# First router's centred rows made by matrix products from centred weights, in a four-block kernel on eight cores

## The chip, the cores and the metric

The kernel runs on all 8 cores of one Trainium2 chip. Each core computes its own 256 of the 2,048 rows and no core talks to another. The metric is the device time in microseconds of the slowest core, and a verdict of faster or slower means a difference of over 2%.

## The reference

Four residual blocks in float32 on x (4 x 512 rows of 128) and a context ctx (4 x 32 rows of 128):

```python
x = x + cross_attention(layernorm(x), ctx, ctx)      # 16 heads of 8; out @ Wo + bo
x = x + moe(layernorm(x))                            # 8 experts, top 2: softmax(x @ Wg + bg), x @ We[e] + be[e]
x = x + memory_block(ctx, layernorm(x))              # shifts rows, 4-tap strided convolution
x = x + moe_swiglu(layernorm(x))                     # 8 experts, top 2, hidden 176: (silu(x w1) * (x w3)) @ w2
```

What matters here is the seam between the first block and the second. The attention block ends in x1 = x + attn @ Wo + bo. The first router needs the rows of x1 less their mean, transposed, as the stationary operand of its products: with c(.) for "less its row mean", logits = (c(x1) @ Wg) * rstd + bg.

## The kernel before

A core holds two tiles of 128 rows, TAIL (index 1) and HEAD (index 0); every loop over them goes `for t in ORDER`, TAIL first. All engines have a program written out by hand, in order, with semaphores between them. There is no scheduler: what stands first in an engine's list runs first.

Products with large weights are made in three passes of the faster format float32r. A matrix is split in a high part (a rounded copy, `..._p[hi]`) and a low part (matrix less high part, `..._p[lo]`), and `three_passes` adds hi x hi, lo x hi and hi x lo. Products in plain float32 appear in the trace as two passes each; a transpose is one pass. The high parts of the weights are made by ScalarE (`high_part`) and VectorE. The low parts of w1, w3 and w2 are made by transfer: ScalarE writes the negated weights to `w_lo` (`negate`, two pieces for each matrix), then GpSimd issues a DMA from memory that adds the weights' exact values on top (lines 317 to 322). ffn0, the first experts' weights with the router's, has its low part from VectorE (first piece, L586) and GpSimd (second piece, L314).

The stages, in the order of TensorE's list:

- 15 products on an idle operand (`keep_clock`), then keys, transposes of the normalised x, queries, maxima.
- `scores(c)` for four groups of heads c, with `less_maxima(c)` (L745) subtracting the transposed maxima; ScalarE takes the exponentials (L372). `values(c, t)` (L772) multiplies the probabilities with V for each c, TAIL and HEAD in turn.
- `start_output(t)`: the bias bo by a product of a matrix of ones with a row tile (L767), then x by the identity (L768), both into `ps_o[t]`. VectorE divides by the sum (rden L596, attn L598), TensorE transposes attn (L786), ScalarE copies it to `aT` (L379), and aT x Wo closes `ps_o[t]` (L789).
- First layernorm statistics on VectorE out of `ps_o` (bn L447, mean_var L451), `centre` (L455) writes the centred rows, TensorE transposes them (L799), ScalarE writes the high part (L341), VectorE the low part (`x_low`, L473), then copies x1 out (L616). GpSimd makes rstd (L293) from var_eps (L459). TensorE fills the waits with 6 and 3 idle products (L707).
- First router on VectorE (`route(0)`, L482 to L522): logits, two largest, exponentials on ScalarE, `scaled`, `gate`, `weight`. TensorE does the experts (`experts(t, half)`) meanwhile. VectorE mixes experts 0 to 3 (`mix`, L629), ScalarE weighs experts 4 to 7 (L394), TensorE adds them up.
- Third and fourth block: statistics again, convolution, second router, then `first(c)` for 11 chunks with w1 and w3 and `second(c)` with w2. `first(0)` waits for the landing of w1's and w3's low parts; the loop from c = 6 on is preceded by waits for w2's parts. GpSimd makes the low part of each hidden chunk (L327).

Of the kernel before, what the change touches and what calls it, by code (L numbers as in the profile page):

```python
# [14 lines left out]
def block_program(nc, x_rows, key_pack, bias_rows, attn_pack, ffn0_pack, be, conv_pack, ctx_rows, w13_pack, w2_pack, out):  # L15
    f32 = mybir.dt.float32
    f32r = mybir.dt.float32r
    ALU = mybir.AluOpType
# [46 lines left out]
    SPLIT = 8  # L65
    ROUND_LAG = 2
# [4 lines left out]
    with es:  # L71
# [6 lines left out]
        def flat(v):  # L78
# [28 lines left out]
        bv, bo, conv_b = [rows[:, D * i:D * i + D] for i in range(3)]  # L107
        bg = rows[:, 3 * D:3 * D + E]
        attn_in = sb("attn_in", [P, 2 * D])
        Wv, Wo = [attn_in[:, D * i:D * i + D] for i in range(2)]  # L110
# [35 lines left out]
        xc = [sb(f"xc{k}", [P, TILES, D]) for k in range(2)]  # L146
# [18 lines left out]
        scaled, weight = sb("scaled", [P, TILES, E]), sb("weight", [P, TILES, E])  # L165
# [19 lines left out]
        ps_pv, ps_aT, ps_o = {HEAD: bank[2], TAIL: bank[3]}, {HEAD: bank[6], TAIL: bank[7]}, {HEAD: bank[4], TAIL: bank[5]}  # L185
        ps_xT = {HEAD: bank[0], TAIL: bank[1]}
        ps_bg = bank[3]
        ps_logits = [bank[2], bank[4]]
        ps_experts = {HEAD: [bank[4], bank[5]], TAIL: [bank[6], bank[7]]}
        ps_gate0T, ps_mix = bank[3], {HEAD: bank[0], TAIL: bank[1]}  # L190
        ps_convZ, ps_moved = bank[6], {HEAD: bank[3], TAIL: bank[2]}
# [15 lines left out]
        w1_negated, w3_negated, w2_negated = sem("w1_negated"), sem("w3_negated"), sem("w2_negated")  # L207
# [14 lines left out]
        centred = [sem(f"centred{k}") for k in range(2)]  # L222

        ffn0_hi_late, ffn0_lo, w1_hi, w1_lo, w3_hi, w3_lo = (sem(s) for s in (
            "ffn0_hi_late_s", "ffn0_lo_s", "w1_hi_s", "w1_lo_s", "w3_hi_s", "w3_lo_s"))
# [54 lines left out]
        def _(pool):  # L280
# [8 lines left out]
            def deviation(k):  # L289

                for n, at in enumerate([slice(t, t + 1) for t in ORDER] if k in BY_TILE else [slice(0, TILES)]):
# [20 lines left out]
                               ).then_inc(K_all_lo_ready, 1)  # L312
            pool.wait_ge(ffn0_hi_late, 1)
# [7 lines left out]
            pool.wait_ge(w2_negated, 2)  # L321
            pool.dma_start(w2_p[lo][:, :], w2_pack[:, 0:P * SPLIT], accum_op=ALU.add).then_inc(w2_lo, 16)
            deviation(2)
            deviation(3)
            for c in range(SPLIT):
                pool.wait_ge(hidden_hi, c + 1)
                pool.tensor_tensor(hidden_p[lo][:, c, :], hidden[:, c, :], hidden_p[hi][:, c, :].bitcast(f32), ALU.subtract  # L327
                                   ).then_inc(hidden_lo, 1)

        @block.scalar  # L330
        def _(act):
# [6 lines left out]
            def x_high(k):  # L338
                for t in ORDER:
                    act.wait_ge(xT_psum[k], turn(t))  # L340
                    act.activation(xT_p[k][hi][:, cols(t)], ps_xT[t][:, 0:P], ACT.Copy).then_inc(xT_hi[k], 1)  # L341
# [47 lines left out]

            act.wait_ge(weight_ready, 1)  # L390
            for t in ORDER:
                act.wait_ge(expert_psum, 2 * turn(t))
# [16 lines left out]
            high_part(w2_p, w2_in, slice(0, P * SPLIT), w2_hi)  # L409
# [22 lines left out]
        def _(dve):  # L432
# [20 lines left out]
            def centre(layer, v, t):  # L453

                dve.tensor_scalar(xc[layer][:, t, :], v, mean_var[:, NORM[layer], t, 0:1], None, ALU.subtract  # L455
                                  ).then_inc(centred[layer], 1)
# [13 lines left out]
            def x_low(k):  # L470
                for t in ORDER:
                    dve.wait_ge(xT_hi[k], turn(t))
                    dve.tensor_tensor(xT_p[k][lo][:, cols(t)], ps_xT[t][:, 0:P], xT_p[k][hi][:, cols(t)].bitcast(f32),  # L473
# [5 lines left out]
            def route(k):  # L479
# [33 lines left out]
                n = step(dve.reciprocal(inv[k][:, :], total[k][:, :]))  # L513
                if k == 0:

                    after(chosen)
                    m = step(dve.tensor_tensor(scaled[:, :, :], picked[k][:, :, :], bc(rstd[:, NORM[k], :]), ALU.mult))
                    after(n)
                    dve.tensor_tensor(gate[k][:, :, :], picked[k][:, :, :], bc(inv[k][:, :]), ALU.mult).then_inc(gate_ready[k], 1)
                    after(m)  # L520
                    dve.tensor_tensor(weight[:, :, :], scaled[:, :, :], bc(inv[k][:, :]), ALU.mult).then_inc(weight_ready, 1)  # L521
                    return  # L522
                after(n)
# [51 lines left out]
            for t in ORDER:  # L575
# [8 lines left out]
            n = step(dve.tensor_copy(ffn0_p[hi][:, PIECES0[0]], ffn0_in[:, PIECES0[0]]))  # L584
            after(n)
            dve.tensor_tensor(ffn0_p[lo][:, PIECES0[0]], ffn0_in[:, PIECES0[0]], ffn0_p[hi][:, PIECES0[0]].bitcast(f32),  # L586
                              ALU.subtract).then_inc(ffn0_lo, 1)
            for v in (gate0T[:, :], gate1T[:, :].bitcast(f32)):
                dve.memset(v, 0.0).then_inc(gateT_zeroed, 1)
            dve.tensor_copy(expert_rows[:, :, :], expert_mask[:, :].unsqueeze(2).broadcast_to([P, E, UNITS])  # L590
                            ).then_inc(expert_rows_ready, 1)

# [8 lines left out]
            for t in ORDER:  # L601
                dve.wait_ge(o_psum, turn(t))
                made[t] = moments(1, ps_o[t][:, 0:D], t)
                if t == TAIL:
                    done[t] = variance(1, t, made[t])
            for t in ORDER:
# [402 lines left out]
```

## Time and profile before

| | |
|---|---|
| median of 3 runs | 45.57 us (45.45 to 46.97) |
| profiled execution, device time | 45.52 us |
| its span, slowest core (core 5) | 43.7 us; the other cores 43.0 to 43.6 |
| busy: TensorE, VectorE, ScalarE, GpSimd | 39.3, 30.8, 26.8, 17.1 us |
| granted TensorE clock, all cores | 1.000 |
| transfers | 5.53 MB, of which 1.97 MB are GpSimd's accumulates |

The span is from the first to the last instruction; the 1.8 us between it and the device time lie around it. Times below are microseconds from the start of the span. Busy shares are averages over stages with quite different limits, so they say little about one edit; what counts is which wait ends last in the stage of the edit.

### The profile page before, as it was taken

How to read it: one execution, taken by the hardware profiler on the slowest of the kernel's cores; microseconds unless marked ns; L12 is line 12 of the kernel's file. 1: busy time of each engine (PE TensorE's matmuls, PEld its weight loads, DVE VectorE, ACT ScalarE, POOL GpSimd, SP SyncE). 2: the span in 40 equal slices, each digit the busy share in tenths (PEclk: the TensorE clock that was granted, in tenths of full speed). 3: DMA queues.
4: the chain of work that ended last, by engine and by line, in shares of the span. 5: the costliest groups of instructions: out<-in, count | busy, mean ns of one | idle time of the engine just before them, and what ended most of it. 6: DMA issues, size and time to landing. Idle time of an engine off the chain costs nothing.

```text
span 43.7 us, 850 instructions; the slowest of 8 cores (43.0 to 43.7 us)
## 1 busy us (share of the span) xinstructions
PE 39.3 (90%) x268; PEld 35.7 (82%) x268; DVE 30.8 (71%) x133; ACT 26.8 (61%) x68; POOL 17.1 (39%) x33
## 2 busy tenths in 40 slices
PE   0999998999999999999999998999999999999600
PEld 0999895979998879878997984999999999989200
DVE  2878584999053778999987698795379999983000
ACT  3950556045963959659992994459757898830300
POOL 4772609000092029944023455000006999970000
PEclk9999999999999999999999999999999999999999
DMA  0296879999998510009899999990000000000011
GB/s 0 68 206 139 113 263 240 290 299 314 300 316 300 229 38 0 0 5 144 178 211 211 216 196 214 217 202 11 0 7 0 15 0 0 0 0 0 0 54 66
DMA packets 1798, 5.53 MB, mean 127 GB/s; under 512 B 225, under 2 KB 770, under 8 KB 1794
## 3 DMA queue, kind: packets, MB, share of 16 engines
q1 hardware_dynamic: 1360, 3.52, 29.5%
q0 software_dynamic: 432, 1.97, 23.4%
q8 instruction: 2, 0.03, 0.3%
q14 instruction: 2, 0.02, 0.1%
q10 hardware_dynamic: 2, 0.00, 0.0%
HBM read 5.35 MB, written 0.13 MB: 125 GB/s over the span
## 4 chain that ended last, share of the span: by engine, by line
PE 65%; DVE 22%; issue 3%; ACT 2%; POOL 1%; DVEq 0%
PE bank L697 10%; PE bank L707 10%; PE bank L701 9%; PE bank L698 9%; DVE mixed L629 5%; PE bank L772 4%; DVE bn L447 3%; PE bank L919 3%; DVE xc L455 2%; PE bank L727 2%; PE bank L745 2%; PE bank L718 2%; PE bank L799 1%; DVE x L635 1%; DVE xn L467 1%
## 5 line engine op out<-in xcount | busy, mean ns | idle before, releaser
L327 POOL TENSOR_TENSOR hidden_lo<-hidden,hidden_hi 128x256 fp32r<-128x256 f32 x8 | 5.8, 740 | 6.4 <-ACT hidden_hi L427 6.2
L707 PE MATMUL bank<-idle_operand 128*128 128x256 f32 x31 | 7.2, 380 | 1.2 <-DVE idle_operand L532 1.2
L293 POOL TENSOR_TENSOR rstd<-var_eps,minus_half 128x1 f32<-128x1 f32 (+1 forms) x7 | 4.0, 572 | 8.3 <-DVE var_eps L459 8.3
L707 PEld LDWEIGHTS bank<-idle_operand 128*128 128x128 f32 x31 | 6.0, 270 | 1.2 <-DVE idle_operand L532 1.2
L697 PE MATMUL bank<-x1T_hi,w_hi 128*128 128x256 f32 x22 | 6.5, 294 | 0.0
L701 PE MATMUL bank<-x1T_lo,w_hi 128*128 128x256 f32 x22 | 6.3, 285 | 0.0
L698 PE MATMUL bank<-x1T_hi,w_lo 128*128 128x256 f32 x22 | 6.2, 281 | 0.0
L676 DVE TENSOR_TENSOR gated<-bank,silu_h 128x256 f32<-128x256 f32 x11 | 4.5, 420 | 1.0 <-ACT silu_h L417 0.6
L682 DVE TENSOR_TENSOR hidden<-bank,gated 128x256 f32<-128x256 f32 x11 | 4.5, 416 | 0.7 <-PE bank L935 0.7
L697 PEld LDWEIGHTS bank<-x1T_hi,w_hi 128*128 128x128 f32 x22 | 4.1, 188 | 0.1
L336 ACT ACTIVATE w_lo<-w_in 128x768 fp32r<-128x768 f32 (+2 forms) x6 | 4.2, 732 | 0.0
L701 PEld LDWEIGHTS bank<-x1T_lo,w_hi 128*128 128x128 f32 x22 | 4.1, 188 | 0.0
L698 PEld LDWEIGHTS bank<-x1T_hi,w_lo 128*128 128x128 f32 x22 | 4.1, 188 | 0.0
L427 ACT ACTIVATE hidden_hi<-hidden 128x256 fp32r<-128x256 f32 x8 | 3.4, 419 | 1.3 <-DVE hidden L682 1.3
L417 ACT ACTIVATE silu_h<-bank 128x256 f32<-128x256 f32 x11 | 4.0, 368 | 0.0
L333 ACT ACTIVATE w_hi<-w_in 128x768 fp32r<-128x768 f32 (+2 forms) x5 | 3.9, 830 | 0.0
L314 POOL TENSOR_TENSOR ffn_lo<-ffn_in,ffn_hi 128x528 fp32r<-128x528 f32 x1 | 1.3, 1314 | 4.4 <-ACT ffn_hi L333 4.4
L394 ACT ACTIVATE weighted<-bank,weight 128x128 f32<-128x128 f32 x8 | 2.2, 356 | 0.5 <-DVE weight L521 0.5
L697 PE MATMUL bank<-hidden_hi,w_hi 128*128 128x256 f32 x8 | 2.3, 293 | 0.0
L701 PE MATMUL bank<-hidden_lo,w_hi 128*128 128x256 f32 x8 | 2.2, 281 | 0.0
L698 PE MATMUL bank<-hidden_hi,w_lo 128*128 128x256 f32 x8 | 2.2, 280 | 0.0
L835 PE MATMUL bank<-weighted,diagonals 128*128 128x128 f32 x16 | 2.1, 275 | 0.0
(175 smaller groups left out, 102.1 us busy)
## 6 DMA issues: line engine op xcount, KB each, us to landing
w_in<-w_pack SPq DMA_DIRECT2D x3, 704.0 KB, 10.5
w_lo<-w_pack POOLq DMA_DIRECT2D x2, 704.0 KB, 9.0
ffn_in<-ffn_pack SPq DMA_DIRECT2D x1, 520.0 KB, 6.6
w_lo<-w_pack POOLq DMA_DIRECT2D x1, 512.0 KB, 11.1
conv_w<-conv_pack SPq DMA_DIRECT2D x1, 256.0 KB, 11.0
keys_in<-key_pack SPq DMA_DIRECT2D x1, 145.0 KB, 3.3
x<-x_rows SPq DMA_DIRECT2D x1, 128.0 KB, 2.5
attn_in<-attn_pack SPq DMA_DIRECT2D x1, 128.0 KB, 3.1
```

Of the source, the lines that this page charges most:

```text
L293: pool.tensor_tensor(rstd[:, k, at], var_eps[:, k, at], minus_half[:, at], ALU.pow).then_inc(rstd_ready[k], 1)
L327: pool.tensor_tensor(hidden_p[lo][:, c, :], hidden[:, c, :], hidden_p[hi][:, c, :].bitcast(f32), ALU.subtract).then_inc(hidden_lo, 1)
L333: act.activation(part[hi][:, at], whole[:, at], ACT.Copy).then_inc(ready, 1)
L336: act.activation(low[:, at], whole[:, at], ACT.Copy, scale=-1.0).then_inc(ready, 1)
L417: act.activation(silu_h[:, c, :], h_bank(c, 0), ACT.Silu).then_inc(silu_ready, 1)
L427: act.activation(hidden_p[hi][:, c - ROUND_LAG, :], hidden[:, c - ROUND_LAG, :], ACT.Copy).then_inc(hidden_hi, 1)
L676: dve.tensor_tensor(gated[:, c, :], h_bank(c, 1), silu_h[:, c, :], ALU.mult).then_inc(gated_ready, 1)
L682: dve.tensor_tensor(hidden[:, c, :], ps_gate, gated[:, c, :], ALU.mult).then_inc(hidden_ready, 1)
L697: pe.matmul(o, lhs[hi], rhs[hi], start=start, stop=False)
L698: pe.matmul(o, lhs[lo], rhs[hi], start=False, stop=False)
L701: return pe.matmul(o, lhs[hi], rhs[lo], start=False, stop=stop)
L707: pe.matmul(free_bank[:, 0:S], idle_operand[:, 0:P], idle_operand[:, :], start=True, stop=True)
```

## The change

- bo comes as 128 equal rows in the attention pack (192 KB instead of 128 KB) and leaves the row of biases.
- GpSimd adds x and bo (`x_bo`), and TensorE starts both outputs with one product ident x x_bo each, placed ahead of `less_maxima(0)`. The products with ones are gone.
- VectorE makes bo and Wo less their row means and, with the mean of x, `xc_bo` = x - mean(x) + centred bo. TensorE forms the transposed centred rows of x1 as xc_bo x ident (`start_centred`) plus centred Wo x aT (`end_centred`). The centring of HEAD and TAIL on VectorE and its two transposes go.
- Values run TAIL first for all c, then HEAD. Of the nine idle products one stays. The first pass of the first experts stands between the router's high and low products.
- ScalarE copies x1 (VectorE did). Its list around that point is reordered, w3's second negation goes behind the exponentials.
- Router: `scaled` is dropped; each tile's weight is one operation on picked, inv and rstd with its own semaphore count, ahead of `gate`.
- w2's low part: no negation and no transfer; GpSimd subtracts, in two pieces, ahead of the hidden chunks; ScalarE makes w2's high part in two pieces. The low part of ffn0's first piece moves from VectorE to GpSimd.
- PSUM banks are reassigned to fit.

```diff
 # GpSimd
+            pool.wait_ge(ld_x, 16)
+            pool.wait_ge(ld_attn, 16)
+            pool.tensor_tensor(x_bo[:, :, :], x[:, :, :], bo_all[:, :].unsqueeze(1).broadcast_to([P, TILES, D]), ALU.add
+                               ).then_inc(x_bo_ready, 1)
+            pool.wait_ge(ffn0_hi_early, 1)
+            pool.tensor_tensor(ffn0_p[lo][:, PIECES0[0]], ffn0_in[:, PIECES0[0]], ffn0_p[hi][:, PIECES0[0]].bitcast(f32),
+                               ALU.subtract).then_inc(ffn0_lo, 1)
...
-            pool.wait_ge(w2_negated, 2)
-            pool.dma_start(w2_p[lo][:, :], w2_pack[:, 0:P * SPLIT], accum_op=ALU.add).then_inc(w2_lo, 16)
             deviation(2)
             deviation(3)
+            for n, at in enumerate(PIECES2):
+                pool.wait_ge(w2_hi, n + 1)
+                pool.tensor_tensor(w2_p[lo][:, at], w2_in[:, at], w2_p[hi][:, at].bitcast(f32), ALU.subtract).then_inc(w2_lo, 1)
 # ScalarE
+            x_high(0)
             negate(w1_p[lo], w13_in[:, 0, :], PIECES[1], w1_negated)
+            act.wait_ge(var_ready[1], 1)
+            for t in ORDER:
+                act.activation(x1[:, t, :], ps_o[t][:, 0:D], ACT.Copy).then_inc(x1_ready, 1)
             act.wait_ge(ld_w3, 16)
+            negate(w3_p[lo], w13_in[:, 1, :], PIECES[0], w3_negated)
+            exponentials(0)
             negate(w3_p[lo], w13_in[:, 1, :], PIECES[1], w3_negated)
-            x_high(0)
-            negate(w3_p[lo], w13_in[:, 1, :], PIECES[0], w3_negated)
-            act.wait_ge(ld_w2, 16)
-            negate(w2_p[lo], w2_in, slice(P * SPLIT // 2, P * SPLIT), w2_negated)
-            exponentials(0)
-            negate(w2_p[lo], w2_in, slice(0, P * SPLIT // 2), w2_negated)
 # VectorE, router
-                    m = step(dve.tensor_tensor(scaled[:, :, :], picked[k][:, :, :], bc(rstd[:, NORM[k], :]), ALU.mult))
+                    for t in ORDER:
+                        dve.scalar_tensor_tensor(weight[:, t, :], picked[k][:, t, :], inv[k][:, t:t + 1],
+                                                 rstd[:, NORM[k], t:t + 1].broadcast_to([P, E]), ALU.mult, ALU.mult
+                                                 ).then_inc(weight_ready, 1)
 # VectorE, ahead of the division by the sums
+            def without_mean(out, whole, i):
+                dve.scalar_tensor_tensor(out, sums[:, i:i + 1].broadcast_to([P, D]), -1.0 / D, whole, ALU.mult, ALU.add
+                                         ).then_inc(centred_inputs, 1)
+            dve.tensor_reduce(sums[:, 0:1], bo_all[:, :], AX.X, ALU.add)
+            n = step(dve.tensor_reduce(sums[:, 1:2], Wo, AX.X, ALU.add))
+            without_mean(bo_centred[:, :], bo_all[:, :], 0)
+            without_mean(Wo_centred[:, :], Wo, 1)
+            for t in ORDER:
+                dve.scalar_tensor_tensor(xc_bo[:, t, :], x[:, t, :], mean_var[:, 0, t, 0:1], bo_centred[:, :],
+                                         ALU.subtract, ALU.add).then_inc(centred_inputs, 1)
 # VectorE, statistics of x1
             for t in ORDER:
                 dve.wait_ge(o_psum, turn(t))
-                made[t] = moments(1, ps_o[t][:, 0:D], t)
...
+                done[t] = variance(1, t, moments(1, ps_o[t][:, 0:D], t))
+            after(done[HEAD])
             offset(1, slice(0, TILES))
+            x_low(0)
             dve.wait_ge(bg_psum, 1)
 # TensorE
+            def start_output(t):
+                pe.matmul(ps_o[t][:, 0:D], ident, x_bo[:, t, :], start=True, stop=False)
+            def start_centred(t):
+                pe.wait_ge(centred_inputs, 2 + turn(t))
+                pe.matmul(ps_xT[0][t][:, 0:P], xc_bo[:, t, :], ident, start=True, stop=False)
+            pe.wait_ge(x_bo_ready, 1)
+            for t in ORDER:
+                start_output(t)
             pe.wait_ge(head_rows_ready, 1)
             pe.wait_ge(maxT_ready, TILES)
             less_maxima(0)
...
             for c in range(NC4):
                 pe.wait_ge(probs_ready, c + 1)
-                for t in ORDER:
-                    values(c, t)
+                values(c, TAIL)
+            for c in range(NC4):
+                values(c, HEAD)
...
+            def end_centred(t):
+                pe.wait_ge(aT_ready, turn(t))
+                pe.matmul(ps_xT[0][t][:, 0:P], Wo_centred[:, :], aT[:, t, :], start=False, stop=True).then_inc(xT_psum[0], 1)
+            attention_transposed(TAIL)
+            start_centred(TAIL)
+            start_centred(HEAD)
+            attention_transposed(HEAD)
+            end_output(TAIL)
+            end_centred(TAIL)
+            end_output(HEAD)
+            end_centred(HEAD)
...
-            keep_clock(bank[7], 6)
-            transposed(0, xc[0], centred[0])
-            keep_clock(bank[7], 3)
+            keep_clock(bank[2], 1)
```

## Rows read from the trace of the kernel before

**Rows 1.** Page, the chain that ended last, shares of the span by engine

```profile
PE 65%; DVE 22%; issue 3%; ACT 2%; POOL 1%; DVEq 0%
```

**Rows 2.** The chain in order of time: start, us, what

```profile
9.88 0.59 PE bank L745 x3
...
10.94 1.74 PE bank L772 x16
...
14.06 0.29 ACT aT L379
...
15.59 0.36 DVE xc L455
...
17.39 0.37 DVE logits L488 x2
...
18.06 0.18 DVE below L497
...
19.48 2.00 DVE mixed L629 x8
...
28.00 0.36 PE bank L697
```

**Rows 3.** Timeline, 9.5 to 13.8: start, us, engine, line, operation, out<-in, count

```profile
9.51 0.28 PE L701 MATMUL bank<-q_lo,K_all_hi 128*128 128x256 f32 x1
...
10.27 1.21 ACT L372 ACTIVATE probsT<-bank 128x256 f32<-128x256 f32 x4 [0.54 <-PE bank L745]
...
13.28 0.29 DVE L598 TENSOR_TENSOR attn<-bank,rden 128x128 f32<-128x128 f32 x1
...
13.75 0.27 PE L786 MATMUL bank<-diagonals,attn 128*128 128x128 f32 x1
```

**Rows 4.** Timeline, 14.9 to 17.4, VectorE and GpSimd

```profile
14.92 0.30 DVE L447 BATCH_NORM_STATS2 bn<-bank 128x6 f32<-128x128 f32 x1
...
15.38 0.17 DVE L451 BATCH_NORM_AGGREGATE mean_var<-bn 128x2 f32<-128x6 f32 x1
...
15.86 0.16 DVE L459 TENSOR_SCALAR var_eps<-mean_var 128x2 f32<-128x2 f32 x1
...
16.09 0.70 POOL L293 TENSOR_TENSOR rstd<-var_eps,minus_half 128x2 f32<-128x2 f32 x1 [2.69 <-DVE var_eps L459]
...
16.27 0.69 DVE L473 TENSOR_TENSOR x0T_lo<-bank,x0T_hi 128x128 fp32r<-128x128 f32 x2 [0.19 <-ACT x0T_hi L341]
...
16.88 0.48 DVE L616 COPY x<-bank 128x128 f32<-128x128 f32 x2
```

**Rows 5.** Timeline, GpSimd's work, and VectorE with and without it

```profile
6.66 1.05 POOL L309 TENSOR_TENSOR K_all_lo<-KT_lo,head_mask 128x512 fp32r<-128x512 f32 x1 [1.53 <-DVE KT_lo L568]
...
9.67 0.69 DVE L586 TENSOR_TENSOR ffn_lo<-ffn_in,ffn_hi 128x512 fp32r<-128x512 f32 x1
...
12.09 1.31 POOL L314 TENSOR_TENSOR ffn_lo<-ffn_in,ffn_hi 128x528 fp32r<-128x528 f32 x1 [4.38 <-ACT ffn_hi L333]
...
31.91 0.42 DVE L682 TENSOR_TENSOR hidden<-bank,gated 128x256 f32<-128x256 f32 x1 [0.69 <-PE bank L935]
...
32.91 0.41 DVE L682 TENSOR_TENSOR hidden<-bank,gated 128x256 f32<-128x256 f32 x1
```

**Rows 6.** Timeline, ScalarE: a pair of negations, and the copy of xc1T

```profile
16.54 1.36 ACT L336 ACTIVATE w_lo<-w_in 128x768 fp32r<-128x768 f32 x2
...
26.96 0.38 ACT L411 ACTIVATE xc1T<-bank 128x256 f32<-128x256 f32 x1 [0.55 <-PE bank L873]
```

**Rows 7.** w3's accumulate; landing of all three; page, GB/s in 40 slices of 1.09

```profile
17.68 1.01 POOL L320 DMA_DIRECT2D w_lo<-w_pack  x1
...
DMA to landing us min/median/max: 7.8/10.3/11.1
...
GB/s 0 68 206 139 113 263 240 290 299 314 300 316 300 229 38 0 0 5 144 178 211 211 216 196 214 217 202 11 0 7 0 15 0 0 0 0 0 0 54 66
```

**Rows 8.** Windows of 1 us: busy of each engine, granted clock, DMA share, GB/s

```profile
7.00:8.00 1.00, 0.80 (x4) 0.58 (x4) 0.81 (x3) 0.51 (x2) 0.71 (x1) 1.00 0.92 260
```

More of the change, by code:

```diff
@@ L106, in block_program @@
         rows = sb("rows", [P, bias_rows.shape[1]])
[L107 to L110, printed above, removed]
+        bv, conv_b = [rows[:, D * i:D * i + D] for i in range(2)]
+        bg = rows[:, 2 * D:2 * D + E]
+        attn_in = sb("attn_in", [P, 3 * D])
+        Wv, Wo, bo_all = [attn_in[:, D * i:D * i + D] for i in range(3)]
+        sums = sb("sums", [P, 2])
+        Wo_centred, bo_centred = sb("Wo_centred", [P, D]), sb("bo_centred", [P, D])
+        x_bo, xc_bo = sb("x_bo", [P, TILES, D]), sb("xc_bo", [P, TILES, D])
         ffn0_in = sb("ffn0_in", [P, W0])
@@ L144, in block_program @@
         xT_p = [[sb(f"x{k}T_{s}", [P, S], f32r) for s in ("hi", "lo")] for k in range(2)]
-        xc = [sb(f"xc{k}", [P, TILES, D]) for k in range(2)]
+        xc = sb("xc", [P, TILES, D])
         xc1T = sb("xc1T", [P, S])
@@ L163, in block_program @@
         bg_all = sb("bg_all", [P, E])
[L165 removed]
+        weight = sb("weight", [P, TILES, E])
         gate_hilo = sb("gate_hilo", [P, TILES, 2 * E], f32r)
@@ L602, in _ @@
                 dve.wait_ge(o_psum, turn(t))
[L603 to L610 removed]
+                done[t] = variance(1, t, moments(1, ps_o[t][:, 0:D], t))
+            after(done[HEAD])
             offset(1, slice(0, TILES))
+            x_low(0)
             dve.wait_ge(bg_psum, 1)
[L613 to L617 removed]
+            after(step(dve.tensor_copy(bg_all[:, :], ps_bg[:, 0:E])))
             route(0)
[L620 removed]
+            dve.wait_ge(x1_ready, TILES)
             summed = {}
@@ L658, in _ @@
             offset(3, slice(TAIL, TAIL + 1))
-            centre(1, ps3[TAIL], TAIL)
+            centre(ps3[TAIL], TAIL)
             dve.tensor_copy(x3[:, TAIL, :], ps3[TAIL]).then_inc(x3_ready, 1)
@@ L662, in _ @@
             deviation(3, ps3[HEAD], HEAD)
-            centre(1, ps3[HEAD], HEAD)
+            centre(ps3[HEAD], HEAD)
             for t in ORDER:
@@ L764, in _ @@
             less_maxima(3)
-            def start_output(t):
-                pe.matmul(ps_o[t][:, 0:D], ones[:, :], bo, start=True, stop=False)
-                pe.matmul(ps_o[t][:, 0:D], ident, x[:, t, :], start=False, stop=False)
             def values(c, t):
@@ L809, in _ @@
                               start=(turn(t) == 1 and part == hi), stop=False)
+            first_pass(TAIL, 0)
             for t in ORDER:
@@ L814, in _, with low_passes @@
             last.then_inc(logit_psum[0], 1)
+            def low_passes(t, half):
+                at = slice(XW // 2 * half, XW // 2 * (half + 1))
+                pe.matmul(ps_experts[t][half][:, :], xT_p[0][hi][:, cols(t)], ffn0_p[lo][:, at], start=False, stop=False)
+                pe.matmul(ps_experts[t][half][:, :], xT_p[0][lo][:, cols(t)], ffn0_p[hi][:, at], start=False, stop=True
+                          ).then_inc(expert_psum, 1)
             def experts(t, half):
-                three_passes(ps_experts[t][half][:, :], [a[:, cols(t)] for a in xT_p[0]],
-                             [w[:, XW // 2 * half:XW // 2 * (half + 1)] for w in ffn0_p]).then_inc(expert_psum, 1)
-            experts(TAIL, 0)
+                first_pass(t, half)
+                low_passes(t, half)
+            low_passes(TAIL, 0)
             experts(TAIL, 1)
@@ L882, in _ @@
             centred_transposed(HEAD)
-            transposed(1, xn[NORM[1]], xn_ready[NORM[1]])
+            for t in ORDER:
+                pe.wait_ge(xn_ready[NORM[1]], turn(t))
+                pe.transpose(ps_xT[1][t][:, 0:P], xn[NORM[1]][:, t, :], ident).then_inc(xT_psum[1], 1)
             pe.wait_ge(xcT_ready, 1)
```

89 lines of the change are left out of this document (38 added, 51 removed).

## The prediction, made before the changed kernel was run

> **What bounds the kernel now.** I read the chain of waits first. TensorE holds most of it and VectorE the next largest share [rows 1], but the two lie in different places. From 28.00 us on [rows 2] the chain is TensorE alone, one product after another until the output copy; nothing in the change touches that stretch except who makes w2's low part. What an edit before it is worth is therefore how much earlier the first product of the second experts (28.00) can start. Ahead of that come four stages that hand over one to the other: scores and values on TensorE (9.88 to 12.68), output projection and layernorm, routing and mixing on VectorE (17.39 to 21.48), and the second layernorm with its router. The change works in the first two stages and slightly in the third. I then read the timeline of these stages for what each instruction waited for [rows 3, 4], the GpSimd and ScalarE queues for the work that is moved there [rows 5, 6], and last the transfers that GpSimd issues [rows 7], because the change moves them.
>
> **Scores and values.** Two products per tile of ident with x_bo are put ahead of less_maxima. A float32 product of this size is two passes, 0.109 us apart (16 passes in 1.74 us) [rows 2], so 4 x 0.109 = 0.44 us. The last pass of scores(2) starts at 9.51 [rows 3], the next could start at 9.63, and less_maxima starts at 9.88 [rows 2], held by the copies of the maxima. So 0.25 of the 0.44 lie in a wait and less_maxima moves by +0.2. x_bo itself has a cover: GpSimd's K_all_lo ends at 7.71 [rows 5], and a GpSimd operation on 256 elements at 2.5 ns each (1.31 us for 528) [rows 5] is about 0.7, so x_bo is there at 8.5, 1.1 us early; without that cover each late microsecond is a microsecond of the end.
>
> The exponentials end at 11.48 [rows 3] and move with less_maxima to 11.68. All TAIL values now go first, so the last pair of TAIL waits for the fourth exponential: about 11.73 instead of 11.63, +0.1. Then 8 HEAD passes, the last starting at 11.73 + 9 x 0.109 = 12.71 and ended, a pass lasting 0.27 [rows 3], at 12.98 against 10.94 + 1.74 = 12.68 before [rows 2]: +0.3. A result is usable 0.31 after its last pass starts (HEAD's transpose 13.75, its copy 14.06) [rows 2, 3]. HEAD: rden at 13.02, attn 0.28 later, ended at 13.6. Before, HEAD's rden stood behind TAIL's attn on VectorE and attn began at 13.28, ending at 13.57 [rows 3]; then TensorE came to the transpose only at 13.75 [rows 3], behind the four passes of start_output(HEAD). Now TAIL's attn is done by 12.8, the four passes of start_centred lie in 12.9 to 13.4, and HEAD's transpose starts at 13.65. aT of HEAD starts at about 14.0 instead of 14.06 [rows 2]. Four reordered steps, net gain 0.05.
>
> VectorE gets two reductions and four elementwise operations, all on 128 elements, 0.25 from start to start (8 mixes in 2.00, [rows 2]), with a wait between them about 1.6 us. It loses ffn0's low part, 0.69 [rows 5]. They start at 10.2 and end at 11.8, ahead of TAIL's rden at 12.15. GpSimd takes that low part at 2.5 ns an element, 9.7 to 11.0, then the late one, which waits for ScalarE and ran 12.09 to 13.40 [rows 5]; shifted by 0.2 it ends at 13.6, and TensorE asks for it at 14.9. The attention pack grows by 64 KB; at the 240 to 300 GB/s of that stretch [rows 7] the loads behind it slip by 0.3 us. ffn0's landing is behind VectorE's first use by 0.2 or so in either case; bounds 0 to 0.1 for that.
>
> **Output projection to first logits.** This is where the gain is. Before, bn of HEAD stood at 14.92, its mean at 15.38, then centre of HEAD 15.59 to 15.94, transpose, copy of the high part, low part ended at 16.27 + 0.69 = 16.96 [rows 2, 4], logits at 17.39. Now end_centred gives the transposed rows directly: end_output(HEAD) at 14.35 (two passes; the second of a first pair came 0.19 behind), end_centred at 14.65 and 14.76, usable at 15.07, high part of HEAD on ScalarE until 15.4. That is earlier than VectorE is free: bn of HEAD at 14.88 for 0.30, then its mean, 0.17, then var_eps, 0.15, so x_low begins at 15.5 and, with the 0.69 for two [rows 4], ends at 16.2. Low part to logits took 17.39 - 16.96 = 0.43, so the logits come at 16.63. Gain 0.76, and now VectorE's statistics are late, no longer the transposes. The 0.48 of x1 copies had filled VectorE from 16.88 to 17.36 [rows 4]; on ScalarE they run after w1's negation, 16.0 to 16.6, and are asked for only by the HEAD products at 17.6. rstd needs 0.70 on GpSimd [rows 4], 15.6 to 16.3: hidden by 0.3. ScalarE's queue then has negation of w3's first piece (0.7, [rows 6]) until 17.3 and the exponential, asked for at 17.5 (its input was ready at 18.24, 0.85 behind the logits, [rows 2]): hidden, with 0.2 to spare, and another 0.2 before the sum needs it. The extra first_pass of the experts sits in TensorE's wait for x_low.
>
> **Routing and mixing.** `scaled` goes, weight becomes two operations, gate is behind them: three small operations before, three after, from the moment the reciprocal ends. VectorE 0; ScalarE gets TAIL's weights 0.1 earlier. The mixes then start at 18.72 and all until 28.00 moves by the 0.76.
>
> **Weights of the second layer.** w3's accumulate was issued at 17.68 [rows 7]; now its second negation stands behind the exponential, and ScalarE ends it at 17.73 + 0.68 = 18.4, so it is issued 0.7 later. Of the three accumulates (landing 7.8, 10.3 and 11.1 after issue, [rows 7]) w3's was in at 27.98, asked for at 28.52, half a microsecond. But the three shared about 200 GB/s, and w2's 0.5 MB is gone. w1 and w3 are 1.44 MB: 7.2 us at that rate, from 18.9 (w1's accumulate will be issued at 16.2, 0.5 earlier than before, and traffic had begun at about 19.4, [rows 7]) to 26.1, with a slow start 26.8. Asked for at 27.75. I take nothing for it. Bounds: 0, and the rival below. The Trainium skill (DMA: Bandwidth & Descriptors, Anatomy of one DMA) gives a fit for a GpSimd-issued transfer of 2.0 us plus bytes over 436e3 per us, an estimate of 3.7 us for 0.72 MB; the 7.8 us of the first one do not agree with it here, and by it w3 would land before 23.
>
> w2's low part becomes two GpSimd operations of 512 elements, 1.3 us each: GpSimd is free from 26.2 and done by 28.8; TensorE asks at 32.3. Two copies for w2's high part instead of one cost ScalarE 0.1, covered by the 0.55 it idled before the copy of xc1T [rows 6]; without that cover it would be 0.1 of the end.
>
> **The sum.** 0.76 of 43.7 gives a span of 42.9. The profiled execution took 45.52, 1.8 around the span, and the median 45.57 is 0.05 above it: 45.57 - 0.76 = 44.81. 2% of this kernel is 0.91, about what a measurement can tell from no change, so I forecast a gain inside it.
>
> **Rivals.** (a) More: if the x_bo passes are hidden whole, or TAIL's last values do not wait, HEAD's chain up to x_low starts 0.1 to 0.3 earlier: 44.5. For: only 0.2 + 0.1 stand against it. Against: both costs are read off rows that stand right beside the edit, and nothing else of that stretch is cut.
> (b) GpSimd and VectorE slow each other. Now the early low part (1.3 us) lies beside six new VectorE operations that read only SBUF, and w2's low part beside the second normalisation. The same VectorE operation took 0.42 alone and 0.41 beside GpSimd [rows 5], but one of its inputs is PSUM; no row shows it for two SBUF inputs. If those doubled, the new work ends at 13.1 instead of 11.8, HEAD's attn is 0.1 to 0.2 late, and xn of HEAD 0.29 late: 45.2 to 45.3. The Trainium skill (GPSIMD Engine Reference, Specifications) says that the two share SBUF interfaces, with contention when a VectorE instruction has two SBUF inputs or uses both ports: that is this rival.
> (c) Slower than before: w3's landing goes by its issue. If it still takes 10.3 from 18.4, it lands at 28.7, and the products with w3 start at 28.75 instead of 28.52: 45.8; with the 11.1 of the third transfer 46.6. It decides from a landing later than 27.75. For: 0.7 later issue and only 0.5 of slack. Against: the transfer that shared its bandwidth is gone.
> (d) TensorE's clock. Nine idle products become one, and TensorE is about half busy from 14.9 to 16.4. In all slices the granted clock was 1.00, that is 2.4 GHz, even with 0.80 busy in the microsecond from 7 [rows 8], but that is thicker than what comes. At 1.2 GHz the 11 expert passes of 512 columns behind it take 0.43 instead of 0.21 us each, 2.4 in all: 47.
>
> **How the numbers follow.** Forecast 44.8, chance 0.62, own range 44.45 to 45.15; (a) 0.13; (b) 0.12; (c) 0.08; (d) 0.05. The range 44.4 to 45.5 leaves out (c), (d) and a little of (a). Faster by over 2% (below 44.66) are (a) and a third of the forecast: 0.34. Slower by over 2% (above 46.5) are (d) and the far end of (c): 0.06. Within 2%: 0.60.
>
> **What the changed kernel should show.** less_maxima 0.2 later; HEAD's aT within 0.1 of 14.06; x_low of HEAD ended near 16.2 and directly behind var_eps, with no wait for ScalarE; logits at 16.6; the first product with w1 at 27.2 and no wait for w3; no wait for w2's low part; granted clock 1.00. I am wrong if aT of HEAD moves by more than 0.2, if x_low waits for the high part, or if TensorE waits for a landing.

## The result: 3.2% slower, and the profile after

The changed kernel takes 47.28 us against 45.60 (medians of 6), with a ratio of 1.032, 95% interval 1.027 to 1.038. In some executions of the kernels here a core or two are late from their first products on, at a clock near 1.00, and the ratios leave out such disturbed executions and those with one die slower than the other (of the changed kernel 46.91 and 47.20 stay), while the medians are of all. I had forecast 44.8 with a range of 44.4 to 45.5. Both the sign and the range were missed.

The profiled execution took 46.67. The spans and granted clocks of its cores show that two different things are mixed in it. Four of the eight cores are shown, and the line of slices (tenths of full clock, 40 equal slices of the span) is that of core 1, one of the three with a low clock.

```profile
core 0: 43.6 us, clock 1.000
core 1: 44.9 us, clock 0.962
core 2: 44.9 us, clock 0.962
core 3: 43.2 us, clock 0.996
```

```profile
PEclk9999999999999999999999999555999999999999
```

Cores that kept the clock end when they did before (43.2 to 43.7, against 43.0 to 43.7); the three others end at 44.9, that is 1.2 to 1.7 later, and show about 3.4 us at 1.2 GHz. A core record is the span and clock of one core in one execution. In seven executions 27 of 56 core records have a clock near 0.96, and the slowest of eight cores sets the time, so every execution pays. Of 336 core records of the kernel before, taken in the three sessions of the experiments, one did.

Core 0 is undisturbed, in both kernels with a span of 43.6, and is compared with itself from here on. First its lines before the change: the first logits, xn of HEAD, and the first product with w1.

```profile
17.27 0.36 DVE L488 SCALAR_TENSOR_TENSOR logits<-bank,rstd,bg_all 128x8 f32<-128x8 f32 x2
...
26.82 0.28 DVE L668 TENSOR_SCALAR xn<-xc,rstd 128x128 f32<-128x128 f32 x1 [0.21 <-POOL rstd L293]
...
27.86 0.39 PE L697 MATMUL bank<-x1T_hi,w_hi 128*128 128x256 f32 x1
```

Its chain after the change, in order of time, in the stretch of [rows 2]:

```profile
13.12 0.30 DVE attn L623
...
15.24 0.18 DVE var_eps L473
...
15.48 0.72 POOL rstd L298
...
16.32 0.37 DVE logits L502 x2
...
25.30 0.56 POOL rstd L298
25.85 0.03 issue
25.88 1.29 DVE xn L685
27.17 0.04 issue
27.21 0.33 PE bank L926
```

No centre and no transpose stand in the chain any more, and the first logits start at 16.32. On this core they started at 17.27 before: 0.95 gained, more than the 0.76 of the forecast. (Cores reach this stretch up to 0.7 apart, but from less_maxima to the first logits each of the eight took 7.51 or 7.52 before and 6.50 or 6.51 after.) The lead is still there when xn of HEAD starts, 25.88 against 26.82. Then that one operation takes 1.28, where it took 0.28 before. The timeline of VectorE, GpSimd and TensorE around it:

```profile
25.30 0.54 POOL L298 TENSOR_TENSOR rstd<-var_eps,minus_half 128x1 f32<-128x1 f32 x1 [0.58 <-DVE var_eps L473]
25.40 0.28 DVE L685 TENSOR_SCALAR xn<-xc,rstd 128x128 f32<-128x128 f32 x1
...
25.81 2.49 POOL L337 TENSOR_TENSOR w_lo<-w_in,w_hi 128x512 fp32r<-128x512 f32 x2
25.88 1.28 DVE L685 TENSOR_SCALAR xn<-xc,rstd 128x128 f32<-128x128 f32 x1 [0.21 <-POOL rstd L298]
...
27.21 0.33 PE L926 MATMUL bank<-diagonals,xn 128*128 128x128 f32 x1 [1.16 <-DVE xn L685]
...
27.91 0.39 PE L714 MATMUL bank<-x1T_hi,w_hi 128*128 128x256 f32 x1
```

GpSimd finishes the power for HEAD at 25.84 and its first subtraction for w2, recorded from 25.81, follows at once (1.26 us, to 27.07). VectorE starts xn 0.07 after the subtraction's start and ends it at 27.16, 0.09 after the subtraction's end. TAIL's xn, which ran before that, took 0.28. The first product with w1 starts at 27.91, on this core at 27.86 before: the lead is gone to the last tenth. TensorE has waited 1.16 us for xn, and on some cores this is followed by the fall of the clock. Windows of core 2, columns as in [rows 8], the engines in the order TensorE, its weight loads, VectorE, ScalarE, GpSimd:

```profile
26.00:27.00 1.00, 0.19 (x2) 0.19 (x3) 1.00 (x3) 0.06 (x1) 1.00 (x2) 1.00 0.03 6
...
28.00:29.00 1.00, 1.00 (x8) 1.00 (x8) 0.93 (x11) 0.61 (x2) 0.00 (x0) 0.63 0.00 0
29.00:30.00 1.00, 1.00 (x6) 1.00 (x6) 0.65 (x5) 0.99 (x2) 0.00 (x0) 0.50 0.00 0
30.00:31.00 1.00, 1.00 (x7) 1.00 (x6) 0.42 (x1) 0.29 (x1) 0.00 (x0) 0.50 0.00 0
31.00:32.00 1.00, 1.00 (x8) 0.88 (x7) 0.00 (x0) 0.00 (x0) 0.00 (x0) 0.67 0.00 0
```

TensorE is 0.19 busy in the microsecond from 26; from about 28.3 the granted clock is 0.50 (1.2 GHz), in the part that is bound by TensorE. Core 2 ends at 44.9; core 3, whose first product is at the same place (27.5) and which kept its clock, at 43.2. The hole is 1.15 or 1.16 us on all eight cores, and three fell. On core 0 TensorE was only 0.05 busy in the same microsecond and the clock stayed at 1.00, so what decides which cores fall stays open.

The earlier stretch shows the same hold once more, off the path:

```profile
9.53 1.55 POOL L323 TENSOR_TENSOR ffn_lo<-ffn_in,ffn_hi 128x512 fp32r<-128x512 f32 x1 [1.23 <-DVE ffn_hi L597]
...
10.36 0.87 DVE L604 SCALAR_TENSOR_TENSOR bo_centred<-sums,attn_in 128x128 f32<-128x128 f32 x1
...
11.16 0.28 DVE L604 SCALAR_TENSOR_TENSOR Wo_centred<-sums,attn_in 128x128 f32<-128x128 f32 x1
```

bo_centred ends at 11.23, GpSimd's subtraction at 11.08; its twin on Wo right behind takes 0.28.

### The profile page after: what moved, and what is told of

Read it like the earlier page. It is cut to its first block, busy times and chain, and to the rows that moved or that the text cites. A ratio compares the mean times of both kernels' runs of the same rounds, so it can differ in the third digit from the quotient of the medians.

```text
span 44.9 us, 848 instructions; the slowest of 8 cores (43.2 to 44.9 us)
## 1 busy us (share of the span) xinstructions
PE 39.5 (88%) x262; PEld 35.6 (79%) x262; DVE 31.9 (71%) x134; ACT 26.3 (59%) x69; POOL 20.9 (46%) x36
## 3 DMA queue, kind: packets, MB, share of 16 engines
q1 hardware_dynamic: 1360, 3.58, 27.9%
q0 software_dynamic: 288, 1.44, 18.2%
## 4 chain that ended last, share of the span: by engine, by line
PE 63%; DVE 22%; POOL 4%; issue 3%; ACT 1%; DVEq 0%
PE bank L714 11%; PE bank L718 10%; PE bank L715 10%; PE bank L724 8%; PE bank L796 4%; DVE mixed L646 4%; POOL rstd L298 4%; PE bank L962 3%; DVE xn L685 3%; DVE bn L462 3%; PE bank L744 2%; PE bank L739 2%; DVE mean_var L466 2%; DVE var_eps L473 1%; PE bank L814 1%
## 5 line engine op out<-in xcount | busy, mean ns | idle before, releaser
L714 PE MATMUL bank<-x1T_hi,w_hi 128*128 128x256 f32 x22 | 7.2, 326 | 0.0
L718 PE MATMUL bank<-x1T_lo,w_hi 128*128 128x256 f32 x22 | 6.9, 315 | 0.0
L715 PE MATMUL bank<-x1T_hi,w_lo 128*128 128x256 f32 x22 | 6.7, 306 | 0.0
L724 PE MATMUL bank<-idle_operand 128*128 128x256 f32 x23 | 5.5, 382 | 1.2 <-DVE idle_operand L545 1.2
L724 PEld LDWEIGHTS bank<-idle_operand 128*128 128x128 f32 x23 | 4.5, 278 | 1.2 <-DVE idle_operand L545 1.2
L714 PEld LDWEIGHTS bank<-x1T_hi,w_hi 128*128 128x128 f32 x22 | 4.8, 220 | 0.1
L715 PEld LDWEIGHTS bank<-x1T_hi,w_lo 128*128 128x128 f32 x22 | 4.8, 219 | 0.0
L718 PEld LDWEIGHTS bank<-x1T_lo,w_hi 128*128 128x128 f32 x22 | 4.7, 216 | 0.0
L349 ACT ACTIVATE w_lo<-w_in 128x768 fp32r<-128x768 f32 (+1 forms) x4 | 3.2, 793 | 0.0
L337 POOL TENSOR_TENSOR w_lo<-w_in,w_hi 128x512 fp32r<-128x512 f32 x2 | 2.5, 1260 | 0.0
```

The source lines that it names most:

```text
L349: act.activation(low[:, at], whole[:, at], ACT.Copy, scale=-1.0).then_inc(ready, 1)
L714: pe.matmul(o, lhs[hi], rhs[hi], start=start, stop=False)
L715: pe.matmul(o, lhs[lo], rhs[hi], start=False, stop=False)
L718: return pe.matmul(o, lhs[hi], rhs[lo], start=False, stop=stop)
L724: pe.matmul(free_bank[:, 0:S], idle_operand[:, 0:P], idle_operand[:, :], start=True, stop=True)
```

## The experiments

Theory A: a VectorE operation whose inputs all lie in SBUF stands still until GpSimd's running subtraction is done; this takes the gain, and the hole that it makes in TensorE's work costs the clock. Rivals: the clock fell for want of the eight idle products removed near 15 us; GpSimd's new work is late for its own users. A low clock below means a record of 0.97 or less.

**1. Start w2's low part later** (`w2_low_after_route`).

```diff
+            pool.wait_ge(gate_ready[1], 1)
             for n, at in enumerate(PIECES2):
```

> The changed kernel, but GpSimd begins w2's low part only when the second router's gates are ready. Theory A (VectorE's xn of HEAD was held by GpSimd's subtraction for 1.0 us, and the 1.2 us without a product that follows from it cost clock on some cores): xn of HEAD takes 0.28 again, the first product with w1 starts near 26.9 instead of 27.9 on the core that began alike, no core shows a granted clock below 1.00, and the time is 44.5 to 44.7. Rival B (the clock falls because eight idle products ahead of the first router are gone): xn is short, but the clock still falls to 0.96 on some cores and the time stays above 45.8. Rival C (GpSimd becomes late for the hidden chunks): its two subtractions end at about 31.8, asked for at 31.9; if late, 0.1 to 0.5 more.

Measured: ratio to before 0.984 (0.975 to 0.992), lowest 44.59 of four, with only two undisturbed (44.59 and 44.96), so not all within the 44.5 to 44.7 expected. xn of HEAD took 0.29, the first product started between 26.4 and 27.1, and the usual span of a core is 42.6 against 43.4 of before in the same session. One core record of 32 has a low clock, where none was expected. A holds; the missing idle products are missing here too, and the clock stays. GpSimd was in time for the hidden chunks. But in the profiled execution cores 4 and 6 show a new wait. On core 4:

```profile
25.40 0.29 DVE L686 TENSOR_SCALAR xn<-xc,rstd 128x128 f32<-128x128 f32 x1 [0.21 <-POOL rstd L298]
...
27.60 0.39 PE L715 MATMUL bank<-x1T_hi,w_hi 128*128 128x256 f32 x1 [0.46 <-DMA w_lo<-w_pack]
```

w3's accumulate, issued at 17.9 and 18.2 on these, landed 9.7 and 10.0 later. Core 4 lost its clock behind this wait of 0.46 (0.54 busy in the microsecond from 27, then 0.50 granted), and its span is 44.4; core 6 waited longer, 0.72, and kept it (0.996, span 43.5). My rival (c) had been waiting behind (b).

**2. Fill the hole** (`idle_filled`).

```diff
                 pe.transpose(ps_xT[1][t][:, 0:P], xn[NORM[1]][:, t, :], ident).then_inc(xT_psum[1], 1)
+                if t == TAIL:
+                    keep_clock(bank[7], 9)
```

> The changed kernel with nine idle products on TensorE between the transposes of TAIL's and HEAD's xn; the hold of xn stays. Theory A: xn of HEAD still takes 1.28, the first product still starts near 27.9, but the clock stays at 1.00 on all cores, so the time is that of before, 45.5 to 45.8; what separates it from the 47.2 of the changed kernel is the clock alone. Rival B: the clock still falls on some cores and the time stays at 47.

Measured: 45.61, ratio 1.003 (1.000 to 1.006). The hold is unchanged, the clock is back. On core 0:

```profile
25.83 1.32 PE L724 MATMUL bank<-idle_operand 128*128 128x256 f32 x9
25.84 2.52 POOL L337 TENSOR_TENSOR w_lo<-w_in,w_hi 128x512 fp32r<-128x512 f32 x2
25.90 1.31 DVE L685 TENSOR_SCALAR xn<-xc,rstd 128x128 f32<-128x128 f32 x1 [0.21 <-POOL rstd L298]
```

This splits the loss: the hold took back the gain of 0.95 (45.6 is the time of before), and the clock made 1.7 more of it (47.3). Two of 80 core records were low, at 0.928 and spans of 47.1 and 47.3. That is not the 0.96 that the hole left in the changed kernel; it is what experiment 4 shows once for an early hole. Neither was profiled, so their cause is not shown.

**3. Sixteen short operations for two long ones** (`w2_low_in_16`).

```diff
-                pool.tensor_tensor(w2_p[lo][:, at], w2_in[:, at], w2_p[hi][:, at].bitcast(f32), ALU.subtract).then_inc(w2_lo, 1)
+                for i in range(8):
+                    at = slice(P * SPLIT // 2 * n + 64 * i, P * SPLIT // 2 * n + 64 * i + 64)
+                    pool.tensor_tensor(w2_p[lo][:, at], w2_in[:, at], w2_p[hi][:, at].bitcast(f32), ALU.subtract).then_inc(w2_lo, 1)
...
-            pe.wait_ge(w2_lo, len(PIECES2))
+            pe.wait_ge(w2_lo, 16)
```

> The changed kernel with w2's low part in 16 GpSimd operations of 64 elements instead of 2 of 512, at the same place. If VectorE is held until the running GpSimd instruction ends, xn of HEAD takes 0.28 plus at most one short operation (about 0.25 us), so 0.3 to 0.6, and the time is 44.6 to 45.1. If VectorE only gets a small share of a port as long as GpSimd has work, xn still takes 1 us or more and the time stays above 46.5.

Measured: 47.26 in four executions, each with one to three cores over 44.5 at spans of 43.3 for the rest, so the time settles nothing and the core records are read instead. That 43.3 stands against 43.4 of before and 42.6 in experiment 1: with the 1.8 around it that is 45.1, the upper end of the 44.6 to 45.1 expected. On core 5:

```profile
L687 DVE TENSOR_SCALAR xn<-xc,rstd x2: 275/305/335, 25.3 to 25.8; 128x128 f32<-128x128 f32 x2
...
L339 POOL TENSOR_TENSOR w_lo<-w_in,w_hi x16: 307/310/314, 25.7 to 29.9; 128x64 fp32r<-128x64 f32 x16
```

HEAD's xn takes 0.335, so it waited 0.06, less than one short operation. So the hold lasts for the GpSimd instruction that is running, not as long as GpSimd has work. But the sixteen take until 29.9 + 0.3, and now small operations of the router are stretched one after the other (picked, 0.39 for 0.18, and gate, 0.38 for 0.18): TensorE stood 0.54 for the gates where it had not stood before. Shorter pieces spread the cost, they don't remove it.

**4. Read the rows from PSUM** (`xn_from_psum`).

```diff
-                dve.wait_ge(centred, turn(t))
-                dve.tensor_scalar(xn[k][:, t, :], xc[:, t, :], rstd[:, k, t:t + 1], None, ALU.mult
+                dve.tensor_scalar(xn[k][:, t, :], ps3[t], mean_var[:, k, t, 0:1], rstd[:, k, t:t + 1], ALU.subtract, ALU.mult
```

> The changed kernel, but xn of the last layernorm is computed from the rows in PSUM (less mean, times rstd) instead of from the centred rows in SBUF; GpSimd's subtractions stay where they are. If only VectorE instructions with all inputs in SBUF are held, xn of HEAD takes about 0.34, the first product starts near 26.95, and the time is 44.5 to 44.8, unless the small SBUF operations of the second router are held in its place, which would cost 0.3 to 1 us of waiting for the gates. If any VectorE instruction that writes SBUF is held, xn stays at 1.2 us or more and the time at 47.

Measured: 45.28 in the one undisturbed run of four, above the 44.5 to 44.8 expected and within what the expectation allowed for small operations held in xn's place; usual core span 43.1. On core 2, beside GpSimd's subtraction that began at 25.66:

```profile
L684 DVE TENSOR_SCALAR xn<-bank,mean_var,rstd x2: 404/406/409, 25.2 to 25.7; 128x128 f32<-128x128 f32 x2
...
27.54 0.66 DVE L511 TENSOR_TENSOR below<-logits 128x20 f32<-128x20 f32 x1
```

The two lines of xn are one pair: HEAD's takes what TAIL's takes without GpSimd, and the first product starts at 26.88. The hold falls on `below` instead, which reads SBUF twice (0.18 before), 0.5 us that delays the gates. The three other executions hold four cores with a low clock, three of them at 0.926 or 0.927. The trace has one of these, core 6. There ffn0 landed 7.2 us after its issue (5.3 to 6.8 in the kernel before), VectorE's queue of centred inputs was on the path, and two of its operations were held (bo_centred 0.87, and the pair of xc_bo 1.69 for 0.60). TensorE stood 1.24 for attn of TAIL, and from about 14.5 to 21.4 the granted clock was 0.50. That is the early hold of the changed kernel with its cover gone, and it too ends in a hole and a fall of the clock.

**5. The part alone on the kernel before** (`before_w2_low_gpsimd`). Its diff is that of the change for w2: no negation, no transfer, two subtractions on GpSimd behind deviation(3), two copies for the high part.

> The kernel before with one part of the change alone: w2's low part by two GpSimd subtractions, w2's high part in two copies, no negation and no transfer of w2. Theory A (GpSimd's subtraction holds VectorE's xn of HEAD): GpSimd begins at 26.9, as its power for HEAD ends, xn takes about 1.28 instead of 0.29, the first product with w1 starts at 28.9 to 29.0 instead of 28.0, TensorE has 1.2 us without a product before it, the clock falls on some cores, and the time is 46.6 to 48.2. If the loss needs the rest of the change, for instance the missing idle products, this kernel takes 45.5 to 45.7.

Measured: 47.90 (47.71 to 48.05; no interval is given, as all six runs hold cores with a low clock). The lowest of the six lies 2.0 above the highest undisturbed run of before (45.73). On core 7, which kept its clock (span 44.5):

```profile
26.71 2.49 POOL L326 TENSOR_TENSOR w_lo<-w_in,w_hi 128x512 fp32r<-128x512 f32 x2
26.78 1.28 DVE L669 TENSOR_SCALAR xn<-xc,rstd 128x128 f32<-128x128 f32 x1 [0.21 <-POOL rstd L293]
...
28.11 0.33 PE L800 MATMUL bank<-diagonals,xn 128*128 128x128 f32 x1 [1.16 <-DVE xn L669]
```

The same 1.28, on all eight cores (1.27 to 1.28), the same hole of 1.16, and 34 of 48 core records with a low clock. The first product started at 28.4 to 28.8, a little ahead of the 28.9 to 29.0 expected. This one part of the change is enough for both losses, hold and clock, with the idle products in place.

**6. Start it right after xn** (`w2_low_after_xn`): the wait of experiment 1, on xn_ready of both tiles.

> The changed kernel, GpSimd's subtractions for w2 started right after xn of HEAD instead of after the second router's gates. Theory A: xn takes 0.28 and the first product starts near 26.9, but the router's small operations with two SBUF inputs are held in turn (one of them 0.5 to 1.2 us), so the gates come up to 1.2 us later and TensorE waits for them before the fourth chunk, 0.2 to 0.8: 44.8 to 45.4. If only xn's kind of operation (one SBUF input and a scalar) is held: 44.6, as with the start after the gates.

Measured: ratio 1.000 (0.997 to 1.003), 45.38 to 45.63 undisturbed, not the 44.8 to 45.4 expected. xn is short, and the hold moves. On core 0:

```profile
27.13 1.22 DVE L512 TENSOR_TENSOR below<-logits 128x20 f32<-128x20 f32 x1
...
29.98 0.27 PE L975 MATMUL bank<-diagonals,gate_hilo 128*16 128x128 f32 x1 [0.80 <-DVE gate_hilo L542]
```

An operation of 20 elements takes 1.22 us. The gates come a microsecond late and TensorE stands 0.80 for them. I had put 0.2 to 0.8 for this wait; it came at its far end, and the gain went with it. Core 4 stood 0.5 for w3's landing instead, as in experiment 1, and holds the one low clock of 80 core records.

**7. w3 in halves** (`w3_in_halves`), on top of experiment 1.

```diff
-            pool.wait_ge(w3_negated, len(PIECES))
-            pool.dma_start(w3_p[lo][:, :], w13_pack[:, EH:2 * EH], accum_op=ALU.add).then_inc(w3_lo, 16)
+            pool.wait_ge(w3_negated, 1)
+            pool.dma_start(w3_p[lo][:, PIECES[0]], w13_pack[:, EH:EH + PIECES[0].stop], accum_op=ALU.add).then_inc(w3_lo, 16)
+            pool.wait_ge(w3_negated, len(PIECES))
+            pool.dma_start(w3_p[lo][:, PIECES[1]], w13_pack[:, EH + PIECES[1].start:2 * EH], accum_op=ALU.add).then_inc(w3_lo_late, 16)
...
+                    if which == 1 and P * c == PIECES[1].start:
+                        pe.wait_ge(w3_lo_late, 16)
```

> GpSimd's subtractions for w2 after the second router's gates, and w3's accumulate issued in two transfers, the first (six chunks of eleven) right after the first negation at about 17.2, the second at 18.3. In the version without halves two cores of eight waited 0.5 to 0.7 for w3's landing (9.7 and 10.0 us after issue), and one of them then lost clock. If that is the next bound, the first half lands before 26.5 everywhere, no core waits, no granted clock is under 0.99, and the time is 44.4 to 44.7 in nearly every run, ratio to before 0.975 to 0.98. If the extra transfer costs GpSimd's queue instead (0.9 us more of issuing ahead of the next power), that power is asked for only at 21.5 and nothing changes: 44.6 as well. If the halves slow the transfers down, the wait stays: 45 to 46.

Measured: ratio 0.982 (0.978 to 0.987), 44.66 to 44.80 in the three undisturbed runs of six, a little over the 44.4 to 44.7 expected in nearly every run. In the profiled execution no core waited for a landing, and none of 48 core records had a low clock. The time does not tell this version from experiment 1; what the halves show is the wait gone.

**8. No early hold either** (`w3_halves_no_early_hold`): experiment 7 and one more wait of GpSimd.

```diff
             pool.wait_ge(ffn0_hi_early, 1)
+            pool.wait_ge(centred_inputs, 2 + TILES)
```

> As the run before, and GpSimd takes the first piece of ffn0's low part only after VectorE has made the centred inputs. VectorE's centred bo falls from 0.87 to 0.28 us and its queue is free 0.6 earlier. With ffn0 landed in time that queue is not on the path, so no change in the time (44.4 to 44.7); where ffn0 lands late the first router no longer starts late. If GpSimd is then too late with the second piece (asked for at 14.9, expected 14.2), up to 0.3 more.

Measured: 44.67 (lowest 44.41), ratio 0.981 (0.977 to 0.985), none of 56 core records low; as expected, no difference in time to experiment 7 can be told. On core 0 bo_centred is back to its length, and the second piece was in time (done by 13.7, asked for at 14.9 by the forecast):

```profile
10.03 0.29 DVE L609 SCALAR_TENSOR_TENSOR bo_centred<-sums,attn_in 128x128 f32<-128x128 f32 x1
```

This version is 0.9 below the kernel before and 2.6 below the changed one. The 0.9 is clear of no change, but at 1.9% it is not a "faster" by the 2% of this metric; it is about the gain that had been forecast (0.76), in a kernel that does not have the hold.

**9. One input on GpSimd's side** (`gpsimd_one_input`).

```diff
-                pool.tensor_tensor(w2_p[lo][:, at], w2_in[:, at], w2_p[hi][:, at].bitcast(f32), ALU.subtract).then_inc(w2_lo, 1)
+                pool.tensor_scalar(w2_p[lo][:, at], w2_in[:, at], 0.0, None, ALU.mult).then_inc(w2_lo, 1)
```

> The changed kernel, but GpSimd writes w2_lo as w2 times zero, an operation with one SBUF input in place of the subtraction with two; the third pass of the last products then adds nothing, so w2's low part is missing from the result. If any GpSimd operation that streams SBUF holds VectorE's xn, xn of HEAD starts beside it and takes as long as the GpSimd operation of 512 elements, 0.5 to 1.3 us. If the hold needs two inputs on GpSimd's side, xn takes 0.28 and the first product starts at about 26.9.

Measured: 46.81 in two runs, both disturbed, against 46.99 of before in that session, where eight of twelve are; the time says nothing. Core 0:

```profile
25.37 2.96 POOL L337 TENSOR_SCALAR w_lo<-w_in 128x512 fp32r<-128x512 f32 x2
...
25.43 0.63 DVE L685 TENSOR_SCALAR xn<-xc,rstd 128x128 f32<-128x128 f32 x1 [0.21 <-POOL rstd L298]
```

0.63 beside an operation of 1.48 (two in 2.96), and 0.63 or 0.64 on the two other cores read: slowed by 0.35, but not held to the operation's end. That is inside the 0.5 to 1.3 of the first answer but not its mechanism, and not the 0.28 of the second either; how a one-input operation slows xn stays open. `below`, at 27.46 beside the second one, took its usual 0.18.

**10. rstd by tile** (`first_rstd_by_tile`): experiment 8 with a var_eps and a power for each tile in the first router.

> The best version so far (w2 after the gates, w3 in halves, no early hold), with rstd of the first router made for each tile by itself. In the changed kernel VectorE waited 0.46 for GpSimd's power of two columns (0.71 us) before the first logits. One column took 0.54 to 0.57 elsewhere, so HEAD's comes 0.15 earlier, if TAIL's runs in time and the extra var_eps (0.15) does not delay bn of HEAD: 0.05 to 0.15 less, 44.5 to 44.65 against 44.67. If the extra operation sits in the way: no change or 0.1 more.

Measured: 44.42 and 44.74 in the two undisturbed runs of six; with so few they can't be told from 44.67. On core 0 the last wait before the logits is no longer the power but the low products of the router:

```profile
15.81 0.36 DVE L507 SCALAR_TENSOR_TENSOR logits<-bank,rstd,bg_all 128x8 f32<-128x8 f32 x2 [0.40 <-PE bank L852]
```

## Why the prediction was wrong

**The step that failed** is the sentence on w2's low part: "GpSimd is free from 26.2 and done by 28.8; TensorE asks at 32.3". Both ends are right to half a microsecond (2.5 us from 25.8; GpSimd was never late for its users). What it left out is what runs beside it on VectorE in that time. The term was put at nothing, and costs 1.00 on xn and, by the hole behind it, 1.7 in clock: experiments 5 and 1 show that this part alone loses it and that moving it alone gives it back.

**Rival (b)** named the mechanism and was priced wrong. I assumed an operation would take twice its time, 0.29 more for xn, and gave the rival 0.12. The operation is held to the end of GpSimd's instruction, so it takes not twice its own length but the length of the long one: 1.28 beside 1.26. Nothing is taken off that, because the power that releases xn is also what the subtraction waits behind, and both start within 0.07. The order of GpSimd's list could have told it: the power of HEAD stands directly ahead of the new loop. The Trainium skill (GPSIMD Engine Reference, Specifications) names two cases in which VectorE and GpSimd contend for SBUF: a VectorE instruction with two SBUF inputs, and one that uses two ports. The rows agree with the first (`below`, 1.22 for 0.18; bo_centred, 0.87 for 0.28). The Trainium skill (VectorE: DVE Perf Modes, Mode 2×_2P) puts an operation on one SBUF tensor and a scalar, as xn is, in the second case, and says that it cannot run so from PSUM. The rows agree with that too: 1.28 from SBUF, and 0.40 with and without GpSimd beside it from PSUM (experiment 4).

**Rival (d)** priced a fall of the clock at 2.4 (measured 1.7 on core 2) and had its place and cause wrong; that its 47 lies near 47.28 is luck. The eight removed idle products did no harm where (d) looked: TensorE was fully busy from 14 to 17 on core 2, and experiments 1, 7 and 8 leave them out as well, with one low core record in 136. The fall came out of a hole that (b) made. The two rivals were given chances as if independent; the one brought the other.

**Rival (c)** did not decide here, since the late first product (27.9) covered w3's landing:

```profile
18.36 0.88 POOL L332 DMA_DIRECT2D w_lo<-w_pack  x1 [1.18 <-ACT w_lo L349]
...
DMA to landing us min/median/max: 7.0/7.9/8.8
```

18.36 + 8.8 = 27.16 on core 0. I had 26.8 and "no wait". With the first product at 26.9, where the lead of 0.95 would have put it on this core, w3 would be asked for at 27.4, and two of eight cores did wait for it in experiment 1. "I take nothing for it" was too little: on this core the issue 0.8 later (17.56 before) left a margin of 0.2, where the forecast had 1 (26.8 against 27.75).

**The gain** was right in its mechanism and too small: 0.95 on core 0 for 0.76, of which 0.04 is only that this core's last scores came earlier. Lines of core 0:

```profile
15.31 0.48 DVE L487 TENSOR_TENSOR x0T_lo<-bank,x0T_hi 128x128 fp32r<-128x128 f32 x2
...
15.48 0.71 POOL L298 TENSOR_TENSOR rstd<-var_eps,minus_half 128x2 f32<-128x2 f32 x1 [2.15 <-DVE var_eps L473]
...
16.32 0.36 DVE L502 SCALAR_TENSOR_TENSOR logits<-bank,rstd,bg_all 128x8 f32<-128x8 f32 x2 [0.46 <-POOL rstd L298]
```

Two terms were too dear. The pair of x_low takes 0.48, not the 0.69 of [rows 4], which had contained a wait for the second high part. And the four x_bo passes cost 0.11, not 0.2: from the last pass of scores(2) to less_maxima it is 0.37 before (9.38 to 9.75) and 0.48 after (9.34 to 9.82). Against that, "rstd: hidden by 0.3" was wrong: once x_low ends at 15.8, the power is what is late, and the logits waited 0.46 for it, so that low part to logits took 0.53 and not 0.43. x_low directly behind var_eps, without a wait for ScalarE, came as forecast; so did x1 on ScalarE and the exponential.

## What to carry to other kernels

Work moved to an idle engine is not free just because that engine has time. List what runs beside it on the other engines. In this kernel a critical VectorE operation with its inputs in SBUF took the full length of the GpSimd instruction with two inputs that had started ahead of it, so that is the price to put in the sum before such a move. Put such instructions where the other engine reads PSUM, here behind the second router. And where one wait opens a hole of a microsecond in TensorE's work, price the clock with it: here the clock cost more (1.7) than the wait (1.0).

## What the runs showed of the hardware

- GpSimd's subtraction with two SBUF inputs held three kinds of VectorE operations almost exactly to its own end (0.03 to 0.15 past it): a tensor_scalar on SBUF (0.28 became 1.28), a tensor_tensor (0.18 became 1.22) and a scalar_tensor_tensor (0.28 became 0.87), the last two with two SBUF inputs.
- A tensor_scalar with its rows in PSUM was not held (0.40 without and 0.41 beside GpSimd). Two reductions and a cast of 128 elements from SBUF, beside the early subtraction, kept their 0.28 and 0.17. The runs do not show why those pass.
- A GpSimd operation with one SBUF input (1.48) slowed the tensor_scalar from 0.28 to 0.63 and left the tensor_tensor of 20 elements at 0.18.
- GpSimd can pay as well: the early subtraction of 512 elements took 1.55 among VectorE's operations and 1.28 once it was moved behind them (experiment 8).
- On GpSimd 16 subtractions of 64 elements took 4.48 where two of 512 took 2.49 to 2.52, so each further piece cost about 0.14.
- After a hole of 1.16 us 27 of 56 core records of the changed kernel, and 34 of 48 in experiment 5, show a clock near 0.96; in the cores read that is 1.2 GHz for some 3.4 us. With nine idle products in the hole none of 80 did, and two show 0.928.
